# One input load, a reordered query store, inverse roots between weight pieces, and the gate product of the experts on VectorE alone

### What does this kernel compute?

```python
h = layernorm(x)
Q, K, V = (h @ W.T + b for W, b in ((Wq, bq), (Wk, bk), (Wv, bv)))      # 16 heads of 8
scores = (Q @ K.T + einsum('hid,ijd->hij', Q, rel_table[clip(i - j + 127, 0, 254)])) / sqrt(8)
x = x + layernorm(softmax(scores) @ V @ Wo.T + bo)
h = layernorm(x)
g = softmax(h @ gw + gb)                  # 32 experts in 8 groups of 4
# a group's score: the sum of its 2 largest; keep 4 groups, then the 4 largest experts of those
cw = zeros(512, 32); cw[chosen] = g[chosen]
y = sum(cw[:, e, None] * ((silu(h @ w1[e] + b1[e]) * (h @ w3[e] + b3[e])) @ w2[e] + b2[e]) for e in range(32))
y = y + (silu(h @ sw1 + sb1) * (h @ sw3 + sb3)) @ sw2 + sb2             # shared expert
out = x + layernorm(y)
```

### What was edited?

The input comes in one load on SyncE's queue in place of two loads on each of two queues, so that ScalarE's queue begins with the embedding table. The left line is stored after the query stack in place of before it. GpSimd begins its query products after VectorE's first ones, and does the inverse roots of the first half between pieces of the second weight matrix. Three tiles of odd number in place of five are moved by ScalarE, the rest of the odd ones by VectorE; two warming matmuls are left out. In the experts, VectorE multiplies silu with the gate weights straight from PSUM and scales them in the same operation; ScalarE's copies and GpSimd's products are gone, and ScalarE takes over one copy of transposed gate weights in each half.

```diff
--- before.py
+++ after.py
@@ -76,9 +76,9 @@
 GATE_ALSO = {9: 10, 10: 3, 11: 3, 12: 3, 13: 3, 14: 3}
 GATE_STEPS = {t: 2 for t in range(59, 65)}
 EARLY = 1
-ALSO_ACT = (47, 49, 57, 59, 61)
+ALSO_ACT = (47, 49, 59)
 PIECES = 6
-WARM = (3, 5, 1, 1, 2, 7)
+WARM = (3, 5, 1, 1, 2, 5)
 NA13 = 4
 CW_SCALE = 4096.0
 
@@ -202,9 +202,6 @@
             .rearrange("p (s k n) -> p s k n", s=2, k=2)
 
 
-        c_sb = probsT[:, 0, 0:NA13 * HN // P, :].rearrange("p (a t) n -> p a (t n)", a=NA13)
-
-
         scratch = probsT[:, 1, :, :].rearrange("p a b -> p (a b)")
         w_nat = scratch[:, 0:512].rearrange("p (n e) -> p n e", n=4)
         bias_rows = scratch[0:NA, 512:512 + P]
@@ -224,7 +221,7 @@
         A13, C, CW, YE = [S[1], S[2], S[0], O], [T[0], S[3]], [S[3], Y], [T[1], O]
         CW_HI, CW_ROWS = 2 * EXPERTS, 3 * EXPERTS
 
-        s_x = [sem(f"x_loaded{t}") for t in range(NT)]
+        s_x = sem("x_loaded")
         s_wqk = sem("query_key_weights_loaded")
         s_bias = sem("biases_loaded")
         s_rel = sem("embeddings_loaded")
@@ -309,12 +306,12 @@
         s_cw = sem("gate_weights_ready")
         s_cwp = sem("gate_weightsT_in_psum")
         s_cwt = sem("gate_weightsT_ready")
+        s_cwb = sem("gate_weightsT_for_biases")
         s_w13 = sem("expert_weights_split")
         s_pool = sem("gpsimd_steps")
         s_ab = sem("expert_inputs_ready")
         s_c = sem("expert_weights_spread")
         s_silu = sem("silu_ready")
-        s_cc = sem("expert_weights_moved")
         s_g = sem("silu_weighted")
         s_h = sem("hidden_ready")
         s_y = sem("experts_summed")
@@ -355,8 +352,7 @@
 
         @block.sync
         def _(sp):
-            for t in (0, 1):
-                sp.dma_start(x_in[:, t, :], x_v[:, t, :]).then_inc(s_x[t], 16)
+            sp.dma_start(x_in[:, :, :], x_v).then_inc(s_x, 16)
             for n, v in enumerate((bq, bk)):
                 sp.dma_start(bias_rows[n:n + 1, :], v.rearrange("(a n) -> a n", a=1)).then_inc(s_bias, 16)
             for n, r in enumerate((REL - 1, 0)):
@@ -388,9 +384,9 @@
 
             store_line(0, RIGHT)
             load_toeplitz(0, RIGHT, s_toep)
-            store_line(1, LEFT)
             sp.wait_ge(s_ql, 2)
             stack(0, q_stack, q_split, (0, 0, 1), slice(P, SEQ), s_qrest)
+            store_line(1, LEFT)
             load_toeplitz(1, LEFT, s_toepl)
             for n, w in enumerate((Wv, Wo)):
                 sp.dma_start(w_nat[:, 2 + n, :], w).then_inc(s_late, 16)
@@ -508,16 +504,17 @@
                 pool.wait_ge(s_kb, 1)
                 pool.tensor_tensor(out=lo, in0=keys_full, in1=hi, op=ALU.subtract).then_inc(s_kc, 1)
 
-            def split_weights(n, loaded):
+            def split_weights(n, loaded, pieces):
 
                 pool.wait_ge(loaded, 32)
-                for piece in range(PIECES):
+                for piece in pieces:
                     at = slice(piece * NB // PIECES, (piece + 1) * NB // PIECES)
                     pool.tensor_copy(w13_hi[:, n, at, :], w13[:, at, :]).then_inc(s_pool, 1)
                     pool.wait_ge(s_pool, n * PIECES + piece + 1)
                     last = pool.tensor_tensor(out=w13_lo[:, n, at, :], in0=w13[:, at, :], in1=w13_hi[:, n, at, :],
                                               op=ALU.subtract)
-                last.then_inc(s_w13, 1)
+                if piece == PIECES - 1:
+                    last.then_inc(s_w13, 1)
 
 
             def reciprocals_by_query(n):
@@ -531,7 +528,7 @@
                                    .to_broadcast(shape),
                                    in1=eye8[:, :].unsqueeze(1).to_broadcast(shape), op=ALU.mult).then_inc(s_rq, 1)
 
-            pool.wait_ge(s_qst, 1)
+            pool.wait_ge(s_qc0, 1)
             content_queries(slice(CHUNK, 2 * CHUNK))
             content_queries(tiles_of(0))
             pool.wait_ge(s_qr2, 1)
@@ -552,29 +549,17 @@
                 pool.wait_ge(s_qr2, g + 1)
                 position_queries(g, tiles_of(g))
             reciprocals_by_query(0)
-            split_weights(0, s_w1)
-            split_weights(1, s_w3)
-            def weighted_silu(m):
-
-                n, a = spread_blocks(m), buffer(m)
-                pool.wait_ge(s_silu, m + 1)
-                pool.wait_ge(s_cc, n)
-                pool.tensor_tensor(out=act1[:, a, :], in0=act1[:, a, :], in1=c_sb[:, n % NA13, :],
-                                   op=ALU.mult).then_inc(s_g, 1)
-
+            split_weights(0, s_w1, range(PIECES))
+            split_weights(1, s_w3, range(2))
             rstd(1, blocks(0), 1)
+            split_weights(1, s_w3, range(2, 4))
             rstd(2, blocks(0), 1)
+            split_weights(1, s_w3, range(4, PIECES))
             reciprocals_by_query(1)
-            for m in range(HALVES * NB):
-                if block_of(m)[1]:
-                    weighted_silu(m)
-                if m == BY["rstd1"]:
-                    rstd(1, blocks(1), 2)
-                if m == BY["rstd2"]:
-                    rstd(2, blocks(1), 2)
-                if m == BY["rstd3"]:
-                    rstd(3, blocks(0), 1)
-            rstd(3, blocks(1), 2)
+            for n in (1, 2):
+                rstd(n, blocks(1), 2)
+            for n in range(HALVES):
+                rstd(3, blocks(n), n + 1)
 
         @block.vector
         def _(dve):
@@ -595,12 +580,10 @@
                 yield
                 dve.wait_ge(s_dve, value)
 
-            def statistics(n, src, at, loaded=None):
+            def statistics(n, src, at):
 
                 nt = at.stop - at.start
                 for t in range(nt):
-                    if loaded:
-                        dve.wait_ge(loaded[t], 16)
                     last = V.bn_stats(six[:, at.start + t, :], src[:, t, :])
                 yield from then(last)
                 for t in range(at.start, at.stop):
@@ -643,7 +626,8 @@
             V.tensor_reduce(eye8[:, :], ident[:, :].rearrange("p (h d) -> p d h", d=DK), AX, ALU.add)
             step(V.tensor_copy(ident_half[:, :], ident[:, :]))
             core = slice(LINE_CORE, LINE_CORE + REL)
-            for _ in statistics(0, x_in[:, :, :], everything, s_x):
+            dve.wait_ge(s_x, 16)
+            for _ in statistics(0, x_in[:, :, :], everything):
                 pass
 
             def low_line(n, side):
@@ -820,16 +804,18 @@
 
             def weightsT(n):
                 dve.wait_ge(s_cwp, n + 1)
-                V.tensor_copy(cwT_hl[0:CW_HI, half(n)], CW[n][0:CW_HI, 0:HN])
-                V.tensor_copy(cwT[CW_HI:CW_ROWS, half(n)], CW[n][CW_HI:CW_ROWS, 0:HN]).then_inc(s_cwt, 1)
+                V.tensor_copy(cwT_hl[0:CW_HI, half(n)], CW[n][0:CW_HI, 0:HN]).then_inc(s_cwt, 1)
 
             def hidden(m):
 
                 k, a, last = block_of(m)[1], buffer(m), last_in(m)
+                dve.wait_ge(s_silu, m + 1)
                 if k:
-                    dve.wait_ge(s_g, spread_blocks(m))
-                else:
-                    dve.wait_ge(s_silu, m + 1)
+                    n = spread_blocks(m)
+                    dve.wait_ge(s_c, n)
+                    V.scalar_tensor_tensor(act1[:, a, :], C[n % 2][:, 0:HN], 1.0 / CW_SCALE, act1[:, a, :], ALU.mult,
+                                           ALU.mult).then_inc(s_g, 1)
+                    dve.wait_ge(s_g, n)
                 if last is not None:
                     dve.wait_ge(s_y, last + 1)
                 bias = sb3_c if k == 0 else b3_c[:, k - 1:k]
@@ -910,8 +896,6 @@
         @block.scalar
         def _(act):
             A = nc.scalar
-            for t in (2, 3):
-                act.dma_start(x_in[:, t, :], x_v[:, t, :]).then_inc(s_x[t], 16)
             act.dma_start(rel_sb[0:REL_ROWS, :, :], rel.rearrange("(p k) d -> p k d", k=REL_STEP)).then_inc(s_rel, 16)
             for n, w in enumerate((Wq, Wk)):
                 act.dma_start(w_nat[:, n, :], w).then_inc(s_wqk, 16)
@@ -1009,6 +993,11 @@
                                         accum_out=gs[:, 4, t:t + 1])
                 last.then_inc(s_ge, 1)
 
+            def weightsT(n):
+
+                act.wait_ge(s_cwp, n + 1)
+                A.activation(cwT[CW_HI:CW_ROWS, half(n)], CW[n][CW_HI:CW_ROWS, 0:HN], ACT.Copy).then_inc(s_cwb, 1)
+
             def silu(m):
                 k, a, last = block_of(m)[1], buffer(m), last_in(m)
                 act.wait_ge(s_ab, m + 1)
@@ -1016,16 +1005,6 @@
                     act.wait_ge(s_h, last + 1)
                 bias = sb1_c if k == 0 else b1_c[:, k - 1:k]
                 A.activation(act1[:, a, :], A13[a][:, 0:HN], ACT.Silu, bias=bias).then_inc(s_silu, 1)
-
-            def take_weights(m):
-
-                n = spread_blocks(m)
-                act.wait_ge(s_c, n)
-                if n == 1:
-                    act.wait_ge(s_pv, NT - 1)
-                if n > NA13:
-                    act.wait_ge(s_g, n - NA13)
-                A.activation(c_sb[:, n % NA13, :], C[spread_blocks(m) % 2][:, 0:HN], ACT.Copy, scale=1.0 / CW_SCALE).then_inc(s_cc, 1)
 
```

(10 more changed lines are left out.)

### Where does the old version spend its time?

The page is one execution under the profiler, slowest core; times in us unless marked ns, Lnnn a source line. Parts: engine busy times, 40 slices in busy tenths (PEclk is TensorE's granted clock), DMA queues, the critical chain, the costliest instruction groups (busy, mean ns, idle before and its releaser), DMA issues.

```text
span 164.7 us, 4492 instructions; the slowest of 8 cores (161.7 to 164.7 us)
## 1 busy us (share of the span) xinstructions
PE 148.6 (90%) x1704; PEld 111.9 (68%) x1704; DVE 112.8 (69%) x297; ACT 107.6 (65%) x271; POOL 85.3 (52%) x116
## 2 busy tenths in 40 slices
PE   4699898999999999999995999899999779999980
PEld 3677366676567676677673776677978559989970
DVE  2559989688646786577777779646885996455443
ACT  2337599787665868467794899904679655676620
POOL 5279359699992739700993000103661634575521
PEclk9999999999999999999999999999999999999999
DMA  3101132005579100058000000000000000001001
GB/s 73 26 6 50 56 96 68 6 0 167 128 148 241 28 4 0 4 119 157 0 0 4 0 0 6 0 4 4 0 2 4 0 0 0 0 6 32 0 0 32
DMA packets 7086, 6.05 MB, mean 37 GB/s; under 512 B 787, under 2 KB 6426, under 8 KB 7066
## 3 DMA queue, kind: packets, MB, share of 16 engines
q1 hardware_dynamic: 6400, 5.51, 13.7%
q10 hardware_dynamic: 666, 0.27, 0.8%
HBM read 5.01 MB, written 0.77 MB: 35 GB/s over the span
## 4 chain that ended last, share of the span: by engine, by line
PE 44%; POOL 18%; DMA 10%; DVE 10%; issue 7%; ACT 6%; SPq 2%; ACTq 1%; POOLq 1%; DVEq 0%
POOL w_lo L518 6%; PE T L1068 6%; PE O L1227 6%; DMA w<-in_L_ffn_w 5%; PE S L1200 4%; POOL w_hi L516 3%; PE S L1191 3%; PE S L1272 3%; PE S L1274 3%; PE S L1273 3%; POOL qc L485 2%; PE O L1302 2%; POOL qp L495 2%; PE T L1302 2%; DMA rel_sb<-in_L_attn_rel_table 2%
## 5 line engine op out<-in xcount | busy, mean ns | idle before, releaser
L719 DVE TENSOR_REDUCE neg_max<-S 128x1 f32<-128x512 f32 x64 | 41.1, 684 | 16.9 <-PE S L1200 16.6
L980 ACT ACTIVATE probs<-S,neg_max 128x512 f32<-128x512 f32 x64 | 43.5, 691 | 5.0 <-DVE neg_max L719 4.8
L562 POOL TENSOR_TENSOR act<-act,probsT 128x256 f32<-128x256 f32 x32 | 23.1, 728 | 24.8 <-ACT probsT L1028 24.7
L1068 PE MATMUL T<-ident,probs 128*128 128x128 f32 x256 | 33.4, 273 | 0.9 <-ACT probsT L988 0.9
L988 ACT ACTIVATE probsT<-T 128x512 f32<-128x512 f32 x37 | 21.8, 604 | 16.3 <-PE T L1068 16.3
L1068 PEld LDWEIGHTS T<-ident,probs 128*128 128x128 f32 x256 | 28.9, 141 | 2.3 <-ACT probs L980 0.9
L836 DVE SCALAR_TENSOR_TENSOR h_sb<-S,late_cols,act 128x256 f32<-128x256 f32 x30 | 14.3, 481 | 13.1 <-POOL act L562 11.9
L1191 PE MATMUL S<-k_stack,qc 96*32 96x512 f16 x256 | 20.2, 382 | 0.8 <-ACT probs L980 0.6
L1018 ACT ACTIVATE act<-S,late_cols 128x256 f32<-128x256 f32 x30 | 14.3, 477 | 9.0 <-PE S L1274 8.9
L1227 PE MATMUL O<-probsT,v_pad 128*32 128x128 f32 x512 | 19.8, 278 | 0.2 <-ACT v_pad L1045 0.2
L1200 PE MATMUL S<-toep,qp 128*128 128x136 f16 (+31 forms) x128 | 19.8, 277 | 0.0
(11 more groups left out here) (203 smaller groups left out, 236.4 us busy)
## 6 DMA issues: line engine op xcount, KB each, us to landing
toep<-embedding_lines_dram SPq DMA_DIRECT2D x2, 192.0 KB
k_stack<-splits_dram SPq DMA_DIRECT2D x3, 128.0 KB, 2.7
q_stack<-splits_dram SPq DMA_DIRECT2D x3, 96.0 KB, 2.3
splits_dram<-h_sb SPq DMA_DIRECT2D x1, 256.0 KB, 2.0
out_dram<-xn SPq DMA_DIRECT2D x2, 128.0 KB, 1.9
splits_dram<-act SPq DMA_DIRECT2D x1, 192.0 KB, 2.3
x_in<-in_L_attn_x ACTq DMA_DIRECT2D x2, 64.0 KB, 3.1
x_in<-in_L_attn_x SPq DMA_DIRECT2D x2, 64.0 KB, 2.9
```

What stands on the lines that cost most here:

```text
L562: pool.tensor_tensor(out=act1[:, a, :], in0=act1[:, a, :], in1=c_sb[:, n % NA13, :], op=ALU.mult).then_inc(s_g, 1)
L719: V.tensor_reduce(neg_max[:, t:t + 1], S[t % NS][:, :], AX, ALU.max, negate=True).then_inc(s_m, 1)
L980: A.activation(probs[:, t % NE, :], S[t % NS][:, :], ACT.Exp, bias=neg_max[:, t:t + 1], accum_out=sums[:, t:t + 1]).then_inc(s_e, 1)
L1068: last = pe.transpose(bank[:, t * P:(t + 1) * P], src[:, t, :], ident[:, :])
```

### How long did it take before?

| | us |
|---|---|
| time, median of 3 runs (lowest to highest) | 167.83 (167.27 to 171.09) |
| the profiled execution: its time, and the span of its slowest core | 166.43, 164.7 |
| busy over the span: TensorE, VectorE, ScalarE, GpSimd | 148.6, 112.8, 107.6, 85.3 |
| busy in 80 to 95 us: TensorE, VectorE, ScalarE, GpSimd | 12.92, 11.18, 10.72, 7.70 |
| busy in 95 to 105 us | 9.14, 7.81, 9.21, 0.00 |
| busy in 115 to 125 us | 9.59, 8.04, 7.32, 6.28 |
| busy in 125 to 135 us | 8.11, 8.79, 6.88, 4.23 |
| busy in 135 to 145 us | 9.68, 5.82, 6.05, 4.62 |
| busy in 145 to 155 us | 9.70, 5.14, 6.83, 6.29 |

### What happened to the run time?

The edit saved 3.8% of the run time.

The changed kernel took 161.56 us (median of 6 runs, 161.30 to 162.12), the kernel before 167.98 us beside it (167.27 to 171.09). The ratio is 0.9616, with a 95% interval of 0.9563 to 0.9670: faster, by 6.4 us in the medians. The profiled executions took 162.12 and 166.43 us, so the two traces hold only 4.3 us of it: before, the profiled execution lay under its median. Some executions are slow, with a lower granted TensorE clock on some cores; the medians hold them and the ratios leave them out.

A forecast was written before the change was run, and what follows sets the result against it. TensorE was taken to set the pace of attention (about 22 to 104 us), except where it waits, and of the experts. Terms -1.3 - 0.3 - 1.8 - 0.5 + 0.5 - 0.2 = -3.6 us, from 167.8 to 164.2 us, range 161.8 to 167.2.

The forecast's parts named there:

- the experts' product: Expert part: VectorE takes over GpSimd's product, about 0.95 us a block, under TensorE's 1.21 us; net +0.5 us.
- the last block: End of the expert part: the last block runs without GpSimd's hop, -0.2 us.
- The relief: Second gate's steps: VectorE's normalising operations run faster without GpSimd's products beside them, estimated at 4 us over all gate steps.
- The payment: While the second gate runs: some 14 blocks add 7 us to VectorE, which has 3 us idle.
- The start: TensorE's 2.17 us wait for the embedding table: table about 0.9 us sooner, fewer warming matmuls and VectorE undisturbed 0.4 us; -1.3 us.
- The roots: First half's norms: inverse roots between weight pieces remove most of VectorE's 1.73 us and TensorE's 2.08 us waits; -1.8 us.
- The two evictions moved to VectorE: From 95 to 105 us, where ScalarE is nearly full: two evictions go to VectorE, -0.5 us.
- the earlier query stack: Attention part: query stack stored ahead of the left line brings second group of position queries about 1.4 us sooner; -0.3 us.
- The way to a slower kernel: No relief, second gate weights 5 us or more late, nothing from the start: near 169.5 us; slower by over 2%: 0.06.

### Why was the prediction too small: the experts' product gained where a loss was forecast?

The time was forecast at 164.2 us, with a range from 161.8 us, and came out at 161.56 us (161.92 us when it was measured again, just inside that range). The forecast gain was 3.6 us, the measured one 6.4 us (5.6 us by the ratio of the second measurement). The direction was right, the size was not.

The main cause of the measured gain is three separate changes that add: the inverse roots of the first half between the weight pieces, the input as one load with the embedding table first on ScalarE's queue, and the experts' product of silu and gate weights on VectorE alone. Put back one at a time they made the kernel 2.1 to 2.4, 1.6 to 2.0 and 1.3 to 1.6 us slower (163.97, 163.53 and 163.17 us, against 161.56 and 161.92 us for the changed kernel), and all three together brought it to 167.02 us, within noise of the kernel before (ratio 0.9980, 0.9926 to 1.0034).

**The experts' product: the step that failed.** The prediction had VectorE pay 7 us for 14 products, use 3 us of idle time and gain 4 us of relief from GpSimd, which is 7 - 3 - 4 = 0 us; it booked 0.5 us of loss there and 0.2 us of gain at the last block, 0.3 us of loss together. Measured was a gain: 1.3 to 1.6 us by the times, and 1.93 us inside the traces. From the first half's gate weights to the second half's took 24.97 to 24.99 us on every core with the product on GpSimd and 23.71 to 23.73 us with it on VectorE, and from there to the last output 24.37 against 23.70 us.
- The relief was sized right. Seven steps of the second half's norms and gate took 1.43, 1.12, 1.39, 0.65, 0.41, 0.92 and 0.63 us before and 0.60, 0.61, 0.36, 0.17, 0.22, 0.41 and 0.20 us after, 4.0 us less in all. That it comes from GpSimd is shown: with GpSimd doing products of the old size that nobody waits for, the changed kernel took 164.68 us, the pair that takes 0.36 us undisturbed took 0.88 us, and a 0.17 us step took 0.71 us. The Trainium skill, in "SBUF — State Buffer", section "Who interferes with whom", says that a VectorE instruction with two inputs in SBUF contends with a GpSimd one that reads SBUF, and that one with at most one such input, outside the two-port modes, doesn't; by that rule the new product, which reads PSUM and SBUF, should not suffer, and the trace agrees (0.41 us beside GpSimd's products and without them).
- The payment was sized too high. A block's two operations take 0.85 us where one takes 0.40 us in line, so a product adds 0.45 us, and 12 of them, not 14, stand ahead of the second gate's weights: 5.4 us. One copy of transposed gate weights, 0.42 us, leaves VectorE for ScalarE on the same stretch.
- A term was missing. VectorE's waits of 0.17 us and more on that stretch came to 3.9 us before, 2.4 us of them for GpSimd's product or root, and to 1.1 us after: the chain no longer hops over GpSimd. In all, VectorE was busy 19.69 of 24.97 us before and 20.98 of 23.72 us after: 1.3 us more work, 2.5 us less idle time, 1.25 us gained. The prediction used the idle time only as room for the new work.
- Behind the second gate, where 0.2 us were forecast, the traces show 0.67 us, with TensorE full in place of 97% busy. With GpSimd's products that nobody waits for, this stretch took 23.87 us, so 0.50 us of the gain is the hop over ScalarE's copy and GpSimd, and 0.17 us is the relief.

**The start: right in kind, too small.** The prediction took 0.9 us for the table, as much as it is asked for sooner, and 0.4 us for the rest. The input loads alone gave 1.6 to 2.0 us. Besides leaving 0.92 us sooner, the table also took less time on its way: 3.55 us before, under 2.43 us after (asked for at 0.81 us, in use at 3.24 us), when no input load stood ahead of it in its queue. The term was the issue time alone; the trip had to be in it. The one load also brings the last three input tiles 0.8 us sooner (read from 4.06 us on, 4.87 us before), and that was not run apart from the table.

**The roots: near in size, in part by luck.** 1.8 us were forecast, 2.1 to 2.4 us measured with the roots put back behind all pieces. The prediction read the slowest core and held its 1.73 us wait for the kernel's. Two things differ from that.
- The wait depends on the core. Before the change, VectorE waited 1.28 to 1.73 us on four of the eight cores (0, 3, 5, 7), where GpSimd began the second weight matrix at 77.30 to 78.30 us, and 0.28 or 0.29 us on the four where it began at 75.26 to 76.58 us. The four late cores are the four longest of that execution (163.7 to 164.7 us against 161.7 to 163.0 us). With the roots put back, four cores waited under 0.3 us and ended at 158.3 to 158.6 us, ahead of the changed kernel's 158.8 to 160.4 us: there the roots between the pieces cost time (72.25 us and more from the first content scores to the norms, in place of 71.64 to 71.99 us).
- With the roots put back, what the slowest cores lost came with the clock. Two cores with a wait of 1.73 us ended at 161.5 and 162.1 us; behind the wait TensorE's granted clock fell to 0.50 on both, its average over 80 to 105 us was 0.92 to 0.94, and the stretch from the norms to the first gate weights took 21.74 and 21.79 us in place of 20.24 us. A core that waited 1.28 us and kept its clock at 1.00 ended at 159.8 us, no later than the changed kernel's slowest. In the kernel before, the core that waited 1.73 us kept its clock too (TensorE busy 0.65 of 2 us there), so such a wait doesn't always bring the fall. The prediction had no term for it.

**The small terms.** With the three large parts put back, what remains is worth 0.3 us by the ratio, and its interval runs from 1.2 us gained to 0.6 us lost. The two evictions moved to VectorE, forecast at 0.5 us of gain, have the wrong sign: from the norms' transposes to those of the first gate weights took 19.83 or 19.84 us on all cores before, and 20.23 to 20.25 us in every kernel with the moved evictions, on all cores whose clock held, also with the three large parts put back. That is 0.40 us of loss. Of what is left of the change only the evictions act on that stretch, though they were not run alone. On core 3 TensorE's waits for evictions from 95 to 105 us are 0.48 us for one of VectorE and 0.74 us for one of ScalarE after, and 0.24 and 0.62 us, both for ScalarE, before. The 0.3 us for the earlier query stack were not run alone and stay open.

**How the gain adds up.** On core 3 of the two profiled executions: 2.61 us up to the first content scores, 0.16 us from there to the norms, 0.40 us lost by the evictions, 1.25 and 0.67 us in the experts, 4.29 us in all. The 0.16 us are small because this core lost its clock at the start of the changed kernel (the last section). The medians show 6.4 us. In two later measurements of the kernel before, eleven executions took less than 168.5 us: five 165.98 to 166.90 us, with a granted clock of 0.991 or more on their slowest core, and six 167.31 to 168.38 us, with 0.979 to 0.990. The changed kernel's ten executions have 0.989 or more there. The profiled one, of 166.43 us with 1.00 on its slowest core, is of the first kind, and the median of the second. What lowered the clock in those was not traced.

**The way to a slower kernel**, that the relief fails and the second gate is 5 us late, did not come. The products that nobody waits for show how far it goes when the relief is lost but nothing hops: the second gate is 2.2 to 3.2 us late on the stretch behind the first.

### What carries over to other kernels?

Price an operation moved between engines by three terms: what it adds, what the neighbours gain by the engine that falls silent, and the waits on the hop that goes away. The last is easily left out, since it stands in the rows as idle time of the engine that takes the work. For a load at the start, count the trip behind what stands ahead of it in its queue as well as the issue. And when the metric is the slowest of eight cores, look at every core for a wait that hangs on a transfer: it can cost nothing on four of them and set the time through the rest, the more so if TensorE's clock falls behind it.

### What did the runs show of the hardware?

TensorE's clock can fall behind a short thin stretch, and the start of the changed kernel gave some time back by it on core 3. The windows there: stretch, its length, busy time (and instructions) of TensorE, its weight loads, VectorE, ScalarE and GpSimd, the granted clock, the DMA share, GB/s:

```profile
14.00:16.00 2.00, 1.77 (x24) 0.77 (x24) 2.00 (x5) 0.74 (x2) 2.00 (x5) 1.00 0.04 8
16.00:18.00 2.00, 1.22 (x18) 0.37 (x16) 1.78 (x3) 1.98 (x6) 0.85 (x2) 0.78 0.31 98
18.00:20.00 2.00, 2.00 (x14) 1.69 (x11) 1.19 (x2) 1.01 (x6) 0.95 (x1) 0.50 0.26 49
20.00:22.00 2.00, 2.00 (x21) 1.30 (x20) 1.22 (x3) 1.89 (x5) 1.11 (x2) 0.87 0.38 111
```

After a stretch in which TensorE was busy 1.22 of 2 us, the granted clock was 0.50, the lower level of 1.2 GHz, and eight transposes took 1.86 us in place of 1.04 us. On this core the content scores and the norms lie 73.73 us apart; on the other seven, 72.25 to 72.70 us. The second measurement of the changed kernel has the same on its core 0 (TensorE busy 1.22 of 2 us, then 0.50; 73.74 us against 72.26 to 72.38 us). Core 0 of the first execution kept 1.00 throughout its first 20 us, with TensorE busy 1.59 and 1.65 of 2 us from 14 to 18 us. But in the kernel in which GpSimd makes products that nobody waits for, TensorE of core 0 was busy 1.21 us from 16 to 18 us and kept 1.00, so a thin stretch doesn't settle it. That kernel shows the fall on its core 2 in the second gate: TensorE was busy 0.02 us from 126 to 128 us, and the granted clock from 130 to 132 us was 0.50, so a part of the 2.8 to 3.1 us that it lost against the changed kernel is the clock's and not VectorE's. On its core 6, with 1.00 from 124 to 134 us, the stretch between the two gates took 25.92 us, 2.2 us more than in the changed kernel; on the seven others, with 0.83 on average from 124 to 134 us, 26.45 to 26.89 us. So 0.5 to 1.0 us go with the clock.
